# Gate values in two halves, a bf16 bias product and rank comparisons by slices in a graph and expert kernel

### What does this kernel compute?

```python
edge_index = jnp.stack([src, dst])                  # 212,500 sorted edges, 12,500 nodes, D = 256
x = x + gnn(layernorm(x), edge_index, ...)          # attention over the edges
x = x + ffn(layernorm(x)[None], ..., edge_index)[0]

def ffn(x, ...):
    h = (x_flat @ W_gat).reshape(M, HEADS, NUM_EXPERTS)        # 4 heads, 4 experts
    ...                                                        # softmax over each node's edges
    agg = segment_sum(h[src] * alpha[:, :, None], dst) + b_gat
    scores = _layernorm(agg, ln_gamma, ln_beta).reshape(M, HEADS, NUM_EXPERTS).mean(1)
    topk_s, topk_i = jax.lax.top_k(scores, 2)
    w = softmax(topk_s)
    for ei in range(4):
        g = where(topk_i == ei, w, 0.0).sum(-1)
        hh = gelu(x @ W1[ei] + b1[ei])
        out = out + g[..., None] * (hh @ W2[ei] + b2[ei])
```

### Which lines change?

The gates are made for tiles 0 to 49 and then for tiles 50 to 97, each with its own square root and exponential. Mixing begins at slot 172 instead of 175; the late slots are still 176 to 195. For these, b2 is split once into three bf16 parts, which one bf16 matmul with three rows of ones adds up. The ranks of the scores come from six comparisons of slices and a sum, in place of 24 operations on pairs.

```diff
-VALUES = (2, 2, 2, 1, 2, 1, 1)
+VALUES = (3, 4, 3, 3, 1, 2, 1, 1)
...
-SQRT_AT = (SUMS_AT + 3) // 2
-TOP_AT = (SUMS_AT + 5) // 2
-GATES_BY = (SUMS_AT + 6) // 2
-MIX_FROM = GATES_BY + 1
-LATE = -(-MIX_FROM // EXPERTS)
+SQRT_AT = ((SUMS_AT + 1) // 2, (SUMS_AT + 4) // 2)
+TOP_AT = ((SUMS_AT + 2) // 2, (SUMS_AT + 6) // 2)
+MIX_FROM = (SUMS_AT + 3) // 2
+GATES_BY = (SUMS_AT + 7) // 2
+LATE = -(-(GATES_BY + 1) // EXPERTS)
+SCORED = (slice(0, 50), slice(50, TILES))
...
@@ SyncE
                 if n == 60:
                     sp.wait_ge(flags_taken, 1)
+                    sp.wait_ge(late_bias, 1)
...
                 if n == GATES_BY:
-                    sp.wait_ge(top_ready, 1)
+                    sp.wait_ge(top_ready, 2)
@@ ScalarE
-                if n == SQRT_AT:
-                    act.wait_ge(var_ready, 1)
-                    act.activation(mu, var, ACT.Sqrt, bias=eps[:, :]).then_inc(std_made, 1)
-                if n == TOP_AT:
-                    act.wait_ge(top_ready, 1)
-                    act.activation(gates, scores, ACT.Exp).then_inc(top_done, 1)
+                for i, part in enumerate(SCORED):
+                    if n == SQRT_AT[i]:
+                        act.wait_ge(var_ready, i + 1)
+                        act.activation(mu[:, part], var[:, part], ACT.Sqrt, bias=eps[:, :]).then_inc(std_made, 1)
+                    if n == TOP_AT[i]:
+                        act.wait_ge(top_ready, i + 1)
+                        act.activation(gates[:, part], scores[:, part], ACT.Exp).then_inc(top_done, 1)
@@ VectorE
             dve.wait_ge(weights_in, 16 * 5)
+            hi, mid, lo = b2_cut
+            link(dve.tensor_copy(b2_rest, b2_all[0:3].rearrange("p e d -> p (e d)")))
+            for part in (hi, mid):
+                link(dve.tensor_copy(part, b2_rest))
+                link(dve.tensor_tensor(b2_rest, b2_rest, part, ALU.subtract))
+            link(dve.tensor_copy(lo, b2_rest))
+            for k, part in enumerate((hi, mid, lo)):
+                link(dve.tensor_scalar(part, part, bias_pick[:, k:k + 1], None, ALU.mult))
+            link(dve.tensor_tensor(mid, mid, lo, ALU.add))
+            dve.tensor_tensor(b2_parts, mid, hi, ALU.add).then_inc(late_bias, 1)
...
+            def gates_of(i):
+                part = SCORED[i]
+                ...
+                wins = squares_.rearrange("p t (j i) -> p t j i", i=EXPERTS)
+                link(dve.memset(squares_, 0.0))
+                for j in range(EXPERTS):
+                    for others, test in ((slice(0, j), ALU.is_ge), (slice(j + 1, EXPERTS), ALU.is_gt)):
+                        if others.start < others.stop:
+                            m = others.stop - others.start
+                            done.add(dve.tensor_tensor(wins[:, :, j, others], scores_[:, :, others],
+                                                       scores_[:, :, j:j + 1].broadcast_to([P, n, m]), test))
+                dve.wait_ge(dve_done, done.n)
+                link(dve.tensor_reduce(beaten_, wins, AX.X, ALU.add))
...
             def gate_values():
+                first, second = gates_of(0), gates_of(1)
+                for i in range(2):
+                    take_sums(i)
+                    yield
+                for k in range(7):
+                    next(first)
+                    yield
+                    if k == 2:
+                        for i in range(2, 4):
+                            take_sums(i)
+                            yield
+                for _ in second:
+                    yield
@@ TensorE
+                if n == LATE * EXPERTS:
+                    pe.wait_ge(late_bias, 1)
...
                     if late:
-                        ins = pe.matmul(ps[:, at + t * 256:at + (t + 1) * 256], ones_row[:, :], b2_all[0:1, n % 4, :],
+                        ins = pe.matmul(ps[:, at + t * 256:at + (t + 1) * 256], ones_bf[:, :], b2_parts[:, n % 4 * D:(n % 4 + 1) * D],
                                         start=False, stop=True)
```

More of the change, by code:

```diff
@@ L348, in program @@
         fin_in = [sem(f"fin_in{s}") for s in range(MIX_RING)]
-        fin_ready = sem("fin_ready")
+        fin_ready, late_bias = sem("fin_ready"), sem("late_bias")
         off_made = sem("off_made")
@@ L432, in program @@
         gat_bias, gamma, beta = (WK[:, 16896 + HE * i:16896 + HE * (i + 1)] for i in range(3))
+        b2_parts = WK[0:3, 16944:17456].bitcast(BF16)
+        b2_rest = WK[0:3, 14336:15360]
+        b2_cut = [WK[0:3, 15360 + 512 * i:15872 + 512 * i].bitcast(BF16) for i in range(3)]
         mix_bufs = [R1[:, late:late + 2560], WK[:, 14336:14336 + 2560]]
@@ L1449, in _, with take_sums @@
             flags_read.pass_by()
[L1451 to L1465, removed]
+            def take_sums(i):
+                n = 25 if i < 3 else TILES - 75
+                dve.wait_ge(sums_ready, i + 1)
+                bank = (psA, psB)[i % 2]
+                dve.tensor_copy(sums[:, 25 * i:25 * i + n, :].rearrange("p t c -> p (t c)"),
+                                ps[:, bank:bank + n * CH]).then_inc(sums_taken, 1)
@@ new lines, in gates_of, with per_score, per_tile @@
+            def gates_of(i):
+                part = SCORED[i]
+                n = part.stop - part.start
+                sums_, agg_, squares_, den_, scores_, gates_, beaten_ = (
+                    v[:, part, :] for v in (sums, agg, squares, den, scores, gates, beaten))
+                mu_, var_ = mu[:, part], var[:, part]
+                def per_score(v):
+                    return v.rearrange("p (o n) -> p o n", o=1).broadcast_to([P, n, HE])
+                def per_tile(width):
+                    return mu_.rearrange("p (t o) -> p t o", o=1).broadcast_to([P, n, width])
+                dve.wait_ge(sums_taken, 2 * i + 2)
+                link(dve.tensor_scalar(den_, sums_[:, :, HE:HE + 4], 1e-16, None, ALU.add))
+                link(dve.reciprocal(den_, den_))
@@ L1466, in gate_values @@
                 for hd in range(HEADS):
-                    link(dve.tensor_tensor(agg[:, :, hd * 4:hd * 4 + 4], sums[:, :, hd * 4:hd * 4 + 4],
-                                           den[:, :, hd:hd + 1].broadcast_to([P, TILES, 4]), ALU.mult))
+                    done.add(dve.tensor_tensor(agg_[:, :, hd * 4:hd * 4 + 4], sums_[:, :, hd * 4:hd * 4 + 4],
+                                               den_[:, :, hd:hd + 1].broadcast_to([P, n, 4]), ALU.mult))
+                dve.wait_ge(dve_done, done.n)
@@ L1469, in gate_values @@
                 yield
                 dve.wait_ge(gates_need, 48)
[L1471 to L1475, removed]
+                link(dve.tensor_tensor(agg_, agg_, per_score(gat_bias), ALU.add))
@@ L1476, in gate_values @@
+                link(dve.tensor_reduce(mu_, agg_, AX.X, ALU.add))
+                link(dve.tensor_scalar(mu_, mu_, 1.0 / HE, None, ALU.mult))
+                link(dve.tensor_tensor(agg_, agg_, per_tile(HE), ALU.subtract))
                 yield
-                link(dve.tensor_tensor(squares, agg, agg, ALU.mult))
-                link(dve.tensor_reduce(var, squares, AX.X, ALU.add))
-                dve.tensor_scalar(var, var, 1.0 / HE, None, ALU.mult).then_inc(var_ready, 1)
+                link(dve.tensor_tensor(squares_, agg_, agg_, ALU.mult))
@@ L1480, in gate_values @@
+                link(dve.tensor_reduce(var_, squares_, AX.X, ALU.add))
+                dve.tensor_scalar(var_, var_, 1.0 / HE, None, ALU.mult).then_inc(var_ready, 1)
                 yield
[L1481 to L1485, removed]
@@ L1486, in gate_values @@
-                yield
[L1487 to L1501, removed]
-                yield
-                dve.wait_ge(top_done, 1)
-                link(dve.tensor_tensor(beaten, beaten, gates, ALU.mult))
-                link(dve.tensor_reduce(mu, beaten, AX.X, ALU.add))
@@ L1506, in gate_values @@
-                link(dve.reciprocal(mu, mu))
-                link(dve.tensor_tensor(gates, beaten, mu4, ALU.mult))
-                yield
+                dve.wait_ge(std_made, i + 1)
+                link(dve.reciprocal(mu_, mu_))
+                link(dve.tensor_tensor(agg_, agg_, per_tile(HE), ALU.mult))
+                link(dve.tensor_tensor(agg_, agg_, per_score(gamma), ALU.mult))
+                link(dve.tensor_tensor(agg_, agg_, per_score(beta), ALU.add))
+                yield
+                link(dve.tensor_reduce(scores_, agg_.rearrange("p t (h e) -> p t e h", e=EXPERTS), AX.X, ALU.add))
@@ new lines, in gates_of @@
+                link(dve.tensor_scalar(scores_, scores_, 1.0 / HEADS, None, ALU.mult))
+                yield
+                wins = squares_.rearrange("p t (j i) -> p t j i", i=EXPERTS)
[6 more added lines that the diff above has]
+                                                       scores_[:, :, j:j + 1].broadcast_to([P, n, m]), test))
@@ new lines, in gates_of @@
+                dve.wait_ge(dve_done, done.n)
+                link(dve.tensor_reduce(beaten_, wins, AX.X, ALU.add))
```

(14 more changed lines are left out.)

### Where does the old version spend its time?

The page is one execution under the profiler, slowest core; times in us unless marked ns, Lnnn a source line. Parts: engine busy times, 40 slices in busy tenths (PEclk is TensorE's granted clock), DMA queues, the critical chain, the costliest instruction groups (busy, mean ns, idle before and its releaser), DMA issues.

```text
span 5041.6 us, 57682 instructions
## 1 busy us (share of the span) xinstructions
PE 3495.8 (69%) x13909; PEld 2424.2 (48%) x13909; DVE 3160.6 (63%) x7279; ACT 2521.9 (50%) x6782; POOL 3010.6 (60%) x3037
## 2 busy tenths in 40 slices
PE   0454256566666666666656667899999999999886
PEld 0233123233333333333333336777777777777765
DVE  8988966666666666666555558155555555555477
ACT  0222245565565565566656555346464646555321
POOL 0000377777777777777777760577777777777001
PEclk9877677878777777777777776799999999999898
DMA  3111243333333333333443445422222222222177
GB/s 119 60 59 62 51 107 105 103 100 102 103 102 102 102 103 101 96 99 101 106 105 106 106 131 203 138 50 48 49 65 48 46 48 46 48 46 48 38 262 289
DMA packets 270295, 478.85 MB, mean 95 GB/s; under 512 B 78363, under 2 KB 174054, under 8 KB 264348
## 3 DMA queue, kind: packets, MB, share of 16 engines
q0 software_dynamic: 128928, 271.00, 22.5%
q1 hardware_dynamic: 141052, 204.30, 11.8%
HBM read 363.43 MB, written 111.63 MB: 94 GB/s over the span
## 4 chain that ended last, share of the span: by engine, by line
DVE 28%; PE 26%; POOL 23%; issue 12%; DVEq 5%; ACT 3%; DMA 2%; SPq 0%; POOLq 0%
POOL MEM L651 22%; PE ps L1691 16%; DVE MEM L1269 6%; DVEq L1254 4%; DVE MEM L923 2%; DVE MEM L925 2%; PE ps L1758 2%; PE ps L1745 2%; ACT hot L754 2%; PE ps L1721 1%; DVE MEM L936 1%; DVE MEM L937 1%; DVE MEM L1097 1%; PE ps L1630 1%; DMA MEM<-h_table,MEM 1%
## 5 line engine op out<-in xcount | busy, mean ns | idle before, releaser
L638 POOL DMA_INDIRECT MEM<-h_table,MEM x1856 | 1837.9, 990 | 1139.3 <-DVE MEM L1032 555.4
L1691 PE MATMUL ps<-MEM,hot 128*128 128x257 f32 x3712 | 1379.7, 489 | 371.0 <-DVE MEM L1269 304.2
L651 POOL DMA_INDIRECT MEM<-gate_table,FI x1122 | 1131.3, 1008 | 529.0 <-issue 341.6
L1269 DVE SCALAR_TENSOR_TENSOR MEM<-MEM,FI,ps 128x257 f32 x1856 | 894.5, 482 | 725.7 <-PE ps L1691 448.1
L1691 PEld LDWEIGHTS ps<-MEM,hot 128*128 128x128 f32 x3712 | 733.5, 230 | 960.3 <-ACT hot L754 530.6
L733 ACT ACTIVATE hot<-iota_row,FI 128x128 f32<-128x128 f32 x1856 | 735.1, 396 | 384.4 <-PE ps L1691 360.2
L754 ACT ACTIVATE hot<-hot,FI 128x128 f32<-128x128 f32 x1856 | 889.1, 479 | 2.1
L1758 PE MATMUL ps<-MEM 128*128 128x256 f32 x3136 | 752.9, 394 | 19.4 <-ACT MEM L794 19.4
L1745 PE MATMUL ps<-MEM 128*128 128x256 f32 x3136 | 747.3, 393 | 22.0 <-DMA MEM<-xT_tiles 22.0
L1758 PEld LDWEIGHTS ps<-MEM 128*128 128x128 f32 x3136 | 601.8, 196 | 116.4 <-ACT MEM L794 20.2
L1745 PEld LDWEIGHTS ps<-MEM 128*128 128x128 f32 x3136 | 601.1, 196 | 117.3 <-DMA MEM<-in_b 22.1
(11 more groups left out here) (303 smaller groups left out, 3320.7 us busy)
## 6 DMA issues: line engine op xcount, KB each, us to landing
y_rows<-MEM SPq DMA_DIRECT2D x176, 256.0 KB, 2.1
MEM<-y_rows SPq DMA_DIRECT2D x44, 1024.0 KB, 6.3
MEM<-h_table,MEM POOLq DMA_INDIRECT x1856, 2.8
h_table<-MEM SPq DMA_DIRECT2D x196, 128.5 KB, 2.6
MEM<-gate_table,FI POOLq DMA_INDIRECT x1122
x_rows<-MEM SPq DMA_DIRECT2D x14, 896.0 KB, 6.6
xT_tiles<-MEM SPq DMA_DIRECT2D x14, 896.0 KB, 4.1
MEM<-xT_tiles SPq DMA_DIRECT2D x98, 128.0 KB
```

The lines of the kernel that those rows point to most:

```text
L638: pool.indirect_dma_start(rings[c % 2][:, j, :], None, h_table, bass.IndirectOffsetOnAxis(ap=GI.bitcast(I32)[:, q:q + 1], axis=0)).then_in ...
L651: pool.indirect_dma_start(GR[:, c % GATE_RING, j, :], None, gate_table, bass.IndirectOffsetOnAxis(ap=FI.bitcast(I32)[:, q:q + 1], axis=0)) ...
L1269: dve.scalar_tensor_tensor(target, target, falls[:, p, j:j + 1], ps[:, at:at + ROW], ALU.mult, ALU.add).then_inc(added, 1)
L1691: pe.matmul(ps[:, at:at + ROW], hot[:, q % HOTS, :], rings[p][:, j, :], start=True, stop=True).then_inc(summed, 1)
```

### What were the times without the change?

| what | value |
|---|---|
| median of 3 runs | 5043.26 us |
| profiled execution | 5043.34 us, span 5041.6 us |
| TensorE matmul / VectorE / ScalarE / GpSimd busy | 69% / 63% / 50% / 60% of the span |
| share of the chain that ended last: GpSimd L651 (gate gathers) | 22% |
| `fold_sums` on TensorE (L1822) | 4743 to 4782 us |
| ScalarE waits for the variance (L832 on L1479) | 53.2 us, once |
| ScalarE waits for the scores (L835 on L1500) | 15.9 us, once |
| first and last start of a mix operation (L1520) | 4835.5 and 5033.4 us |
| granted clock, 4740 to 4800 / 4800 to 4850 / 4850 to 5000 us | 0.73 / 0.84 / 1.00 |

### Faster or slower?

New time over old: 0.9932, so faster.

The changed kernel took 5010.88 us (median of 4 runs, 5006.87 to 5015.96) against 5043.42 us (median of 4 runs of the kernel before); the ratio is 0.9932, 95% interval 0.9915 to 0.9950. The profiled execution took 5007.64 us, its span is 5005.7 us.

What follows compares the result with a forecast made beforehand. The prediction took the last 300 us as bound by TensorE until about 5002 us, then by VectorE's mixing. It summed 5043 - 19 (late slots) - 16 (last mixes) = 5008 us, range 4996 to 5026.

Steps and rivals of the forecast that it cites:

- The bf16 product: Late slots on TensorE: bias product 0.15 us each instead of 0.62, slot 7.5 to 7.6 us, about 19 us over 19 slots.
- The last mixes: VectorE after the last late slot: 4 groups remain instead of 9, 5 x 3.2 = 16 us less.
- The gate values: Gates before the late slots: hardly move TensorE; slot 175 starts about where it did.
- ScalarE's switches: Gate halves on ScalarE: two square roots and two exponentials, with GELUs held back for each; no time given.
- The b2 split: Some 9 us of VectorE, falling where the gathers bound the time.
- The transfers: DMA, 0.95 busy at 354 GB/s, comes close: a 12% shorter slot asks for more.
- the ring: Nine buffers for the transfers, which can lend a group or two when shorter slots ask for more.
- The way to slower: Split gates leave TensorE waiting in pieces, clock stays lower, late slots 2.4 us longer: about 5075 us; slower 0.04.

### Why the prediction came out, and which step missed

The forecast was 5008 us with a range of 4996 to 5026; 5010.88 us was measured.

The gain has two main causes of nearly the same size. The first is the bias product in the late slots (176 to 195), which run at TensorE's pace: in bf16 it shortens each slot from 8.55 to 7.72 us. With that product alone added to the kernel before, the stretch from the first late product to the last mixes fell from 167.26 to 151.54 us, and with the f32 product put back into the changed kernel it was 167.26 us again. The second is the gates in two halves with the new ranks: together they bring the late slots forward by 15.4 us, as long as no mix stands between their steps. The earlier mixing adds only 4.1 us net.

The measure is the time from the second part of `fold_sums` to the end of the span, 275.45 us before and 240.17 us after. The three figures are successive differences of it, so they make up the whole 35.3 us by construction (15.7 + 15.4 + 4.1, but for rounding). An independent check is that the bf16 product was worth 15.7 us where it was added alone and 15.8 us where it was taken out alone. Whether the halves or the ranks give more of the 15.4 us was not measured: the ranks by pairs were put back only with the early mixing in place, where they cost 7.0 us.

Point by point:

- The bf16 product. The prediction took 0.15 us for one product and a slot of 7.5 to 7.6 us, 19 us in all. The product took 0.21 us, the slot 7.72 us, and the stretch gave 15.7 us: the mechanism was right and the term 3 us too large. The rows of the kernel before had the size: 16 f32 records took 3.45 us, 0.216 us each, and where an f32 product is two records, a bf16 product is one. With 0.21 us the slot comes to 6.90 + 0.42 + 0.41 = 7.73 us, and 19 slots to 15.6 us. In the Trainium skill, the page FP8 and Floating Point Precision (TensorE Precision Notes) states that a true FP32 product takes four passes; a quarter of the 0.62 us f32 product would be an estimate of 0.155 us. The 0.21 us measured is a third of it, so the ratio of passes alone did not give the time.
- The last mixes. Four groups instead of nine after the last slot, 12.76 instead of 28.59 us: 15.8 us, as forecast. But this is not what the earlier mixing is worth.
- The gate values. This step missed. The prediction had them move TensorE hardly at all, because ScalarE, with two square roots and two exponentials, holds back its GELUs, and it read the chain of waits as TensorE's until the last mixes. But from 4782 to 4819 us the chain of the kernel before runs through the gate values on VectorE, and over ScalarE to TensorE:

```profile
4766.22 15.96 PE ps L1822 x96
4782.20 0.65 DVE MEM L1460
...
4818.37 0.58 DVE MEM L1500
...
4819.52 1.28 ACT L794
...
4822.43 5.42 PE ps L1758 x16
```

So what VectorE does there moves TensorE. Slot 175's `outputs`, forecast to start about where they did, started at 4824.50 instead of 4831.14 us. The late slots started only 4 us earlier, but as the balance of two large terms, 15.4 us won by the halves and ranks and 11.8 us lost again. With mixing put back to slot 175 they started 11.8 us sooner still: three early mixes, 3.3 and 6.4 us of VectorE, stand between the steps of the second half, ScalarE's square root and exponential wait for VectorE, and TensorE waits for the GELUs behind them. The early mixing pays 15.8 us at the end and costs 11.8 us at the start; the whole kernel was 4.1 us longer behind the fold without it.
- The ranks. The prediction gave them no term. With the pairs put back in both halves ScalarE's two waits for the scores grew by 3.8 and 3.6 us, and the late slots started 7.0 us later: nearly all of it came through to TensorE.
- ScalarE's switches. Each change of function costs a 1.28 us table load, and from the start of the load, right behind the square root, to the next GELU it is 1.30 us (4772.26 to 4773.56). In the Trainium skill, ScalarE: Activation LUTs (What ACT_TABLE_LOAD costs) puts the load at 1283 ns, as here, and a drain of about 1380 ns on top of it, which this trace does not show; here the measured 1.30 us holds. These switches are small beside ScalarE's waits for VectorE, 36.7, 14.8, 9.4 and 11.5 us.
- The b2 split. It took 8.7 us of VectorE beside the gathers, as forecast, in a stretch where VectorE had waited 10.7 us for TensorE in the kernel before.
- The transfers. The DMA share rose from 0.95 to 0.98 and the rate from 354 to 378 GB/s, and no mix waited; the ring carried it, as forecast.
- The way to slower. The prediction's way to 5075 us was late slots 2.4 us longer at the lower clock. The granted clock was 1.00 from 4850 us to the end of the late slots, as before, so this did not come, and no run shows the 2.4 us; 19 slots of it and 16 us less mixing would make 5073 us.

That the sum came within 3 us is luck in part: two errors cancelled, as the product gave 3 us less and the late slots started 4 us earlier than forecast. The four runs of the changed kernel themselves lie 9 us apart.

### What carries over to other kernels?

Work that is moved earlier to shorten the tail has two terms: what it takes off the end, and what it delays where it is put. If an engine runs in order and others wait for its next result, ask of each inserted operation who waits behind it; here 9.7 us of mixes between two gate steps gave back most of a 15.8 us shorter tail. And when a stage seems not to have moved, look for two terms that cancel before calling it unaffected.

### What did the runs show of the hardware?

An idle stretch of TensorE cost more than its length. In the changed kernel the 16 records of the product of slot 175, after 7.11 us of idle time, took 5.98 us; with mixing put back to slot 175, after 0.91 us of idle time, they took 3.72 us. The granted clock over these two products was 0.60, most of it at the lower level of 1.2 GHz, and 1.00, the upper level of 2.4 GHz:

```profile
4824.50:4830.30 5.80, 5.80 (x16) 4.78 (x17) 5.56 (x15) 1.41 (x4) 0.72 (x1) 0.60 0.88 299
```

```profile
4811.65:4815.20 3.55, 3.55 (x16) 3.15 (x17) 0.00 (x0) 1.41 (x4) 0.00 (x0) 1.00 0.89 256
```

That is how 9.5 us less waiting on ScalarE became 11.8 us on TensorE.
